# Graph layer on one core: VectorE's finish of the output behind the third unit of a pass, its statistics and first guess behind the twelfth

## The chip, the cores and the metric

The kernel runs on one core of a Trainium2 chip. The metric is device time in microseconds (us), lower is better. A core has five engines that run side by side and meet only at semaphores: TensorE (PE, with weight loads shown apart as PEld), VectorE (DVE), ScalarE (ACT), GpSimd (POOL) and SyncE (SP), which issues the transfers.

## The reference, cut to what matters

```
b, n, d = 128, 64, 128
edge_feat = concat(slots[:, :, None, :], slots[:, None, :, :])        # every pair (i, j) of 64 nodes
edge_out  = mlp(edge_feat, We1, be1, ge, bge, We2, be2)               # linear, layernorm, gelu, linear
messages  = einsum('bij,bijd->bid', adjacency * (1 - eye), edge_out)
delta     = mlp(concat(slots, messages), Wn1, bn1, gn, bgn, Wn2, bn2)
return slots + delta
```

All values are float32. The edge part, 64 x 64 pairs for each of 128 graphs, is nearly all of the work; the node part has one row for each of 128 x 64 nodes.

## The kernel before

Four graphs make a quad, and there are 32 quads. A quad's edges are worked off in 16 units. For unit u, TensorE makes two matmuls into one of three PSUM tiles `up` (`u_product`, L742); VectorE multiplies the 128 x 1024 result by the reciprocal deviations of the layer norm and writes `z` to SBUF (`scale`, L618); ScalarE applies gelu and writes `g` (L493); TensorE sums the eight tiles of the unit, weighted by the adjacency, into `msg` with 16 matmuls (`weighted_sum`, L762). With three `up` tiles, the matmuls of unit u wait until VectorE has scaled unit u - 3 (`z_done`).

The program is one loop of 34 passes, written out for each engine in its own order by hand. Pass k works on the units of quad k. Between the units stand pieces of the node part of quad k - 1 and of the end of quad k - 2, and of the preparation of quads k + 1 and k + 2. On every engine the order is fixed in the code and an instruction that waits holds up all that stand behind it.

TensorE's order in a pass: the units are cut into six runs (units 0-2, 3-5, 6-7, 8-10, 11-13, 14-15). Behind the unit matmuls of each run comes one piece, and then the weighted sums of the run before. Behind run 0 it is `node_output(k - 2)` (L791), the last matmul of the node part, which raises `y_full`. Behind run 1 it is `feature_products(k + 2)` (L705, L706), which writes the same PSUM tile `p` and therefore waits for `out_done` of quad k - 2. Behind run 3 come `node_hidden(k - 1)` (L778, L779) and `variances(k + 2)` (L723), behind run 5 `transpose_n1(k - 1)` (L785), which waits for GpSimd's `n1_done`.

VectorE's small pieces in a pass, with their lines:

- `finish` (L608): waits for `y_full`, adds the residual `xb`, writes `outs` and raises `out_done`. SyncE then stores `outs` (L275), and TensorE may write `p`.
- `node_sum` (L591) reads `p` into `hpre` and raises `h_read`; `variance` (L559) reads the variances of quad k + 2 into `ve`.
- `node_stats` (L596, L597): two bn_stats of `hpre`, raises `stats_done`. `node_mean` (L600, L601): two bn_aggr, which wait for `stats_done` and raise `mv_done`. GpSimd's `normalise` (L401 to L407) waits for `mv_done` and makes `n1`.
- `first_guess` (L565): the first guess `y` of the inverse square root, from `ve`. GpSimd's `newton` (L344 on) waits for it.

In passes 0 and 1 there is no quad k - 2, so no `finish`; in passes 30 and 31 there is no quad k + 2, so none of its preparation; in passes 32 and 33 there are no units.

Of the kernel before, what the change touches and what calls it, by code (L numbers as in the profile page):

```python
# [94 lines left out]
def build(nc, xw, w1_in, w2_in, const_in, select_in, out):  # L95
    ctx = ExitStack()
    with ctx:
# [447 lines left out]
        def _(dve):  # L545
# [8 lines left out]
            def variance(k):  # L554

                dve.wait_ge(v_full, k.count())
                if (k - 1).exists():
                    dve.wait_ge(s_done, (k - 1).count())
                nc.vector.tensor_scalar(ve[:].rearrange("q a j -> q (a j)"), p[:, 256:256 + 2 * N] if k.c else first_v, 0.0, EPS,  # L559
                                        ALU.max, ALU.add).then_inc(ve_done, 1)  # L560

            def first_guess(k):

                dve.wait_ge(ve_done, k.count())
                nc.vector.tensor_scalar(y[:].bitcast(I32), ve[:].bitcast(I32), -0.5, float(RSQRT_MAGIC), ALU.mult,  # L565
                                        ALU.add).then_inc(y_done, 1)
# [19 lines left out]
            def node_sum(k):  # L586
                dve.wait_ge(h_full, k.count())
                dve.wait_ge(vb_done, k.count())
                if (k - 1).exists():
                    dve.wait_ge(n1_done, (k - 1).count())  # L590
                nc.vector.tensor_tensor(hpre[:].rearrange("q a f -> q (a f)"), p[:, 0:256],  # L591
                                        vb[:].rearrange("q a f -> q (a f)"), ALU.add).then_inc(h_read, 1)

            def node_stats(k):
                dve.wait_ge(h_read, k.count())
                nc.vector.bn_stats(stats[:, 0], hpre[:, 0])  # L596
                nc.vector.bn_stats(stats[:, 1], hpre[:, 1]).then_inc(stats_done, 1)  # L597

            def node_mean(k):
                nc.vector.bn_aggr(mv[:, 0], stats[:, 0])  # L600
                nc.vector.bn_aggr(mv[:, 1], stats[:, 1]).then_inc(mv_done, 1)  # L601

            def finish(k):
                dve.wait_ge(y_full, k.count())
                dve.wait_ge(xb_done, k.count())
                if (k - 2).exists():
                    dve.wait_ge(out_stored[k.ring(2)], (k - 2).slot_count(2))
                nc.vector.tensor_tensor(outs[:, k.ring(2)].rearrange("q a f -> q (a f)"), p[:, 0:256],  # L608
                                        xb[:, k.ring(2)].rearrange("q a f -> q (a f)"), ALU.add).then_inc(out_done, 1)

            def scale(k, u):

                dve.wait_ge(u_full, k.unit_count(u))
                if u == 0:
                    dve.wait_ge(r_in[k.ring(2)], k.slot_count(2))
                s, tq = divmod(u, 4)
                rv = rwa[k.ring(2)][:, s, TILES * tq:TILES * (tq + 1)]
                nc.vector.tensor_tensor(z[:, u % Z_RING], up[k.unit(u) % U_RING][:],  # L618
                                        rv.unsqueeze(2).to_broadcast([128, TILES, D]), ALU.mult).then_inc(z_done, 1)
# [52 lines left out]
            def iteration(k):  # L672
                for u in range(UNITS):
                    if k.exists():
                        scale(k, u)
                    if u == 0 and k.c == 0:
                        dve.wait_ge(fold_full, 1)
                        nc.vector.tensor_copy(wc[:], p[:, 0:D])
                        nc.vector.tensor_copy(v_r[:], p[:, D:2 * D]).then_inc(fold_done, 1)
                    if u == 1 and (k - 2).exists():  # L680
                        finish(k - 2)
                    if u == 10:
                        if (k + 2).exists():
                            dve.wait_ge(v_full, (k + 2).count())
                        if (k - 1).exists():
                            node_sum(k - 1)
                        if (k + 2).exists():
                            variance(k + 2)
                        if (k - 1).exists():
                            node_stats(k - 1)  # L690
                    if u == 11:
                        if (k - 1).exists():
                            dve.wait_ge(stats_done, (k - 1).count())
                            node_mean(k - 1)
                        if (k + 2).exists():
                            first_guess(k + 2)

            schedule(iteration)

        @block.tensor  # L700
# [234 lines left out]
```

## Time and profile before

| | us |
|---|---|
| median of 3 runs | 737.57 (737.22 to 738.42) |
| the profiled execution's own time | 738.96 |
| its span in the trace | 736.7 |
| PE busy | 695.7 (94%) |
| DVE busy | 658.8 (89%) |
| ACT busy | 611.1 (83%) |
| POOL busy | 471.3 (64%) |

The granted TensorE clock over the span was 0.985 of full speed. One full pass takes 21.71 us (from 357.25 to 378.96 for pass 15). A row of the timeline gives the start, the time from the first start to the last end, and the engine, line and operation, with the count if several are merged; in brackets stands the idle time of the engine before it, where there was some, and what ended it.

### The profile page before, as it was taken

To read this page: it belongs to the slowest core of one execution; us is meant where nothing else is said; L and a number is where in the kernel's file an instruction comes from. 1 tells how busy PE (TensorE), PEld (TensorE's weight loads), DVE (VectorE), ACT (ScalarE), POOL (GpSimd) and SP (SyncE) were. 2 spreads that over 40 slices of the span, in tenths; PEclk is the share of its full clock that TensorE was granted. 3 is DMA by queue.
4 is the path that set the end of the run, shared out by engine and by line. 5 is a ranking of instruction groups with operands and counts; after the bars stand their busy time and mean duration, and the time that the engine had idled before them with its cause. 6 is when DMAs were issued, how large, how long until landed. Compare 5 with 4: busy or idle time off the path is not lost.

```text
span 736.7 us, 25703 instructions
## 1 busy us (share of the span) xinstructions
PE 695.7 (94%) x10916; PEld 558.5 (76%) x10916; DVE 658.8 (89%) x811; ACT 611.1 (83%) x774; POOL 471.3 (64%) x832
## 2 busy tenths in 40 slices
PE   4499999999999999999999999999999999999995
PEld 3377777778777778787777877778777777787773
DVE  5689999999999999999999999999899989999994
ACT  4488888888888888888888888888888888888893
POOL 4836677666667766667766666776656776666612
PEclk9699999999999999999999999999999999999998
DMA  5857777776766876677777676687667587766630
GB/s 179 183 135 153 153 166 169 173 172 149 159 153 153 184 173 158 141 160 162 167 177 168 153 157 150 159 181 175 155 143 166 133 187 174 169 148 138 148 71 15
DMA packets 176306, 114.39 MB, mean 155 GB/s; under 512 B 54848, under 2 KB 165440, under 8 KB 176192
## 3 DMA queue, kind: packets, MB, share of 16 engines
q1 hardware_dynamic: 176192, 112.75, 67.8%
q8 instruction: 86, 1.41, 0.9%
q14 instruction: 28, 0.23, 0.1%
HBM read 81.27 MB, written 31.46 MB: 153 GB/s over the span
## 4 chain that ended last, share of the span: by engine, by line
PE 76%; DVE 17%; issue 4%; DMA 2%; ACT 1%; POOL 0%; SPq 0%; POOLq 0%
PE up L742 29%; PE msg L762 29%; DVE z L618 14%; PE p L723 3%; PE p L705 2%; PE p L706 2%; PE p L778 2%; PE p L779 2%; PE p L712 2%; PE p L710 2%; DVE outs L608 1%; PE p L771 1%; PE p L785 1%; DMA select<-in_pattern 1%; DMA lsta<-store_s 0%
## 5 line engine op out<-in xcount | busy, mean ns | idle before, releaser
L618 DVE TENSOR_TENSOR z<-up,rwa 128x1024 f32<-128x1024 f32 x512 | 599.1, 1218 | 55.3 <-PE up L742 55.3
L493 ACT ACTIVATE g<-z 128x1024 f32<-128x1024 f32 x512 | 539.9, 1062 | 101.9 <-DVE z L618 87.5
L742 PE MATMUL up<-gmov,lsta 114*128 114x512 f32 x1024 | 302.1, 421 | 21.6 <-DVE z L618 13.0
L762 PE MATMUL msg<-g,wsel 128*32 128x129 f32 x8192 | 267.1, 276 | 1.4 <-ACT ms L475 0.7
L742 PEld LDWEIGHTS up<-gmov,lsta 114*128 114x128 f32 x1024 | 182.7, 196 | 96.7 <-issue 41.2
L762 PEld LDWEIGHTS msg<-g,wsel 128*32 128x32 f32 x8192 | 214.0, 110 | 35.6 <-issue 22.2
L401 POOL TENSOR_TENSOR vpe<-mv,eps 128x2 f32<-128x2 f32 x32 | 6.3, 197 | 182.1 <-DVE mv L601 182.1
L345 POOL TENSOR_TENSOR nt<-nt,ve 128x128 f32<-128x128 f32 x93 | 43.0, 462 | 7.3
L329 POOL TENSOR_TENSOR ab_hl<-ab,ab_hl 128x512 fp32r<-128x512 f32 x32 | 41.5, 1297 | 2.6
L346 POOL TENSOR_TENSOR nt<-newton_c,nt 128x128 f32<-128x128 f32 x93 | 37.3, 401 | 7.3
L344 POOL TENSOR_TENSOR nt<-y 128x128 f32<-128x128 f32 x93 | 37.5, 403 | 4.9
L320 POOL TENSOR_TENSOR sq<-abT 128x512 f32<-128x512 f32 x32 | 33.4, 1044 | 9.7 <-ACT abT L455 9.7
L377 POOL TENSOR_TENSOR wsel<-xin,const 128x512 f32<-128x512 f32 x32 | 35.6, 1114 | 0.0
L349 POOL TENSOR_TENSOR y<-y,nt 128x128 f32<-128x128 f32 x62 | 28.8, 464 | 4.8
L364 POOL TENSOR_TENSOR s_hl<-ve,r 128x128 fp32r<-128x128 f32 x64 | 28.4, 466 | 0.0
L705 PE MATMUL p<-xin,w1c 128*128 128x256 f32 x64 | 20.8, 407 | 6.9 <-DVE w_ab L631 5.8
L386 POOL TENSOR_TENSOR vb<-v_r,ms 128x256 f32<-128x256 f32 x32 | 19.7, 616 | 11.7 <-ACT ms L475 11.7
L368 POOL TENSOR_TENSOR s_hl<-std,s_hl 128x256 fp32r<-128x256 f32 x32 | 23.7, 740 | 4.6
L327 POOL CAST ab_hl<-ab 128x512 fp32r<-128x512 f32 x32 | 19.7, 616 | 10.2 <-ACT ab L461 10.2
L778 PE MATMUL p<-wc,mT 128*128 128x128 f32 x128 | 24.8, 275 | 0.6 <-ACT mT L481 0.6
L389 POOL TENSOR_TENSOR vb<-vb,w 128x256 f32<-128x256 f32 x32 | 23.6, 737 | 2.5
L779 PE MATMUL p<-w_h,xin 128*128 128x128 f32 x128 | 24.7, 275 | 0.0
(107 smaller groups left out, 677.0 us busy)
## 6 DMA issues: line engine op xcount, KB each, us to landing
gmov<-store_ab SPq DMA_DIRECT2D x64, 512.0 KB, 5.4
xin<-in_xw SPq DMA_DIRECT2D x32, 576.0 KB, 7.0
store_ab<-ab_hl SPq DMA_DIRECT2D x32, 512.0 KB, 3.8
gmov<-store_ab SPq DMA_DIRECT2D x64, 256.0 KB, 5.8
store_s<-s_hl SPq DMA_DIRECT2D x32, 256.0 KB, 2.6
lsta<-store_s SPq DMA_DIRECT2D x128, 64.0 KB
out_x<-outs SPq DMA_DIRECT2D x32, 128.0 KB, 4.5
store_r<-rT SPq DMA_DIRECT2D x32, 64.0 KB, 1.8
```

What stands on the lines that cost most here:

```text
L329: nc.gpsimd.tensor_tensor(ab_hl[:, :, :, 1], ab[:], ab_hl[:, :, :, 0].bitcast(F32), ALU.subtract).then_inc(lo_done, 1)
L344: step(nc.gpsimd.tensor_tensor(nt[:, 0], y[:], y[:], ALU.mult))
L345: step(nc.gpsimd.tensor_tensor(nt[:, 1], nt[:, 0], ve[:], ALU.mult))
L346: step(nc.gpsimd.tensor_tensor(nt[:, 0], newton_c[:, n:n + 1].unsqueeze(2).to_broadcast([128, 2, N]), nt[:, 1], ALU.subtract))
L377: nc.gpsimd.tensor_tensor(wsel[k.ring(2)][:, :, 0:4].rearrange("q (a t) p -> q a t p", a=2), w.unsqueeze(3).to_broadcast([128, 2, 64, 4]), ...
L493: nc.scalar.activation(g[:, slot, :, 0:D], z[:, slot], ACT.Gelu).then_inc(g_done, 1)
L618: nc.vector.tensor_tensor(z[:, u % Z_RING], up[k.unit(u) % U_RING][:], rv.unsqueeze(2).to_broadcast([128, TILES, D]), ALU.mult).then_inc(z ...
L705: nc.tensor.matmul(p[:, 0:256], w1c[:, 0], xT, start=True, stop=True)
L742: last = nc.tensor.matmul(up[n % U_RING][:, 4 * par:4 * par + 4, :].rearrange("q t f -> q (t f)"), selector[:, h], gmov[pair][0:K_ROWS, 2 ...
L762: last = nc.tensor.matmul(msg[32 * c:32 * c + 32, 0:D + 1], ws[:, at0:at0 + 32], g[:, u % Z_RING, tile, 0:D + 1], start=(u % 8 == 0 and tl ...
L778: nc.tensor.matmul(o, mT[:, a], wc[:], start=True, stop=False)
L779: last = nc.tensor.matmul(o, xin[:, k.ring(X_RING), a, XT:XT + 128], w_h[:], start=False, stop=True)
```

## The change

Three instructions' places move on VectorE, and nothing else does; no instruction is added or removed and the other engines' programs are the same, row for row.

```diff
-                    if u == 1 and (k - 2).exists():
+                    if u == 2 and (k - 2).exists():
                         finish(k - 2)
                     if u == 10:
...
                         if (k + 2).exists():
                             variance(k + 2)
+                    if u == 11:
                         if (k - 1).exists():
                             node_stats(k - 1)
-                    if u == 11:
+                        if (k + 2).exists():
+                            first_guess(k + 2)
                         if (k - 1).exists():
                             dve.wait_ge(stats_done, (k - 1).count())
                             node_mean(k - 1)
-                        if (k + 2).exists():
-                            first_guess(k + 2)
```

VectorE's program around the beginning of a pass and its eleventh unit, before the change; the row that waits for `r_in0` is unit 0 of a pass, the x4 ahead of it are units 12 to 15 of the pass before, and `outs` is the finish:

```order
L618 TENSOR_TENSOR z<-up,rwa 128x1024 [waits u_full] x4
L618 TENSOR_TENSOR z<-up,rwa 128x1024 [waits r_in0,u_full]
L618 TENSOR_TENSOR z<-up,rwa 128x1024 [waits u_full]
L608 TENSOR_TENSOR outs<-p,xb 128x256 [waits out_stored0,xb_done,y_full]
L618 TENSOR_TENSOR z<-up,rwa 128x1024 [waits u_full] x9
```

The same place after the change:

```order
L618 TENSOR_TENSOR z<-up,rwa 128x1024 [waits u_full] x4
L618 TENSOR_TENSOR z<-up,rwa 128x1024 [waits r_in0,u_full]
L618 TENSOR_TENSOR z<-up,rwa 128x1024 [waits u_full] x2
L608 TENSOR_TENSOR outs<-p,xb 128x256 [waits out_stored0,xb_done,y_full]
L618 TENSOR_TENSOR z<-up,rwa 128x1024 [waits u_full] x8
```

The finish has changed places with the scaling of unit 2. The second place is VectorE's program around unit 11 (the single `z` row between the small ones), before the change:

```order
L591 TENSOR_TENSOR hpre<-p,vb 128x256 [waits vb_done,n1_done,h_full,v_full]
L559 TENSOR_SCALAR ve<-p 128x128 [waits s_done,v_full]
L596 BN_STATS stats<-hpre 128x6 [waits h_read]
L597 BN_STATS stats<-hpre 128x6
L618 TENSOR_TENSOR z<-up,rwa 128x1024 [waits u_full]
L600 BN_AGGR mv<-stats 128x2 [waits stats_done]
L601 BN_AGGR mv<-stats 128x2
L565 TENSOR_SCALAR y<-ve 128x128 [waits ve_done]
L618 TENSOR_TENSOR z<-up,rwa 128x1024 [waits u_full] x4
```

And after the change:

```order
L591 TENSOR_TENSOR hpre<-p,vb 128x256 [waits vb_done,n1_done,h_full,v_full]
L559 TENSOR_SCALAR ve<-p 128x128 [waits s_done,v_full]
L618 TENSOR_TENSOR z<-up,rwa 128x1024 [waits u_full]
L596 BN_STATS stats<-hpre 128x6 [waits h_read]
L597 BN_STATS stats<-hpre 128x6
L565 TENSOR_SCALAR y<-ve 128x128 [waits ve_done]
L600 BN_AGGR mv<-stats 128x2 [waits stats_done]
L601 BN_AGGR mv<-stats 128x2
L618 TENSOR_TENSOR z<-up,rwa 128x1024 [waits u_full] x4
```

The two bn_stats stand behind unit 11 instead of ahead of it, and the first guess stands between them and the two bn_aggr.

## Rows read from the trace of the kernel before

**Rows 1.** The page: busy time, share of the span and instructions of each engine.

```profile
PE 695.7 (94%) x10916; PEld 558.5 (76%) x10916; DVE 658.8 (89%) x811; ACT 611.1 (83%) x774; POOL 471.3 (64%) x832
```

**Rows 2.** Waits, whole trace: engine, line, releaser, us in total, times, longest.

```profile
DVE z L618 <- PE up L742: 55.3, 124, 2.1
...
PE up L742 <- DVE z L618: 13.0, 33, 1.2
```

**Rows 3.** Chain of work that ended last, pass 15: start, us, what.

```profile
359.60 0.33 DVE outs L608
```

**Rows 4.** Timeline of VectorE, pass 15: units 0 and 1, finish, units 2 and 3.

```profile
357.25 2.36 DVE L618 TENSOR_TENSOR z<-up,rwa 128x1024 f32<-128x1024 f32 x2 [0.46 <-PE up L742]
359.52 0.41 DVE L608 TENSOR_TENSOR outs<-p,xb 128x256 f32<-128x256 f32 x1
359.85 2.35 DVE L618 TENSOR_TENSOR z<-up,rwa 128x1024 f32<-128x1024 f32 x2
```

**Rows 5.** Timeline of TensorE, pass 15: run 0; unit 5; first feature weights.

```profile
356.47 1.67 PE L742 MATMUL up<-gmov,lsta 114*128 114x512 f32 x6
...
361.12 0.74 PE L742 MATMUL up<-gmov,lsta 114*128 114x512 f32 x2 [0.37 <-DVE z L618]
...
361.47 0.42 PEld L705 LDWEIGHTS p<-xin,w1c 128*128 128x128 f32 x2
```

**Rows 6.** Timeline of VectorE, pass 15: around unit 11, to pass 16.

```profile
371.75 0.28 DVE L596 BATCH_NORM_STATS2 stats<-hpre 128x6 f32<-128x128 f32 x1
371.95 0.28 DVE L597 BATCH_NORM_STATS2 stats<-hpre 128x6 f32<-128x128 f32 x1
372.18 1.22 DVE L618 TENSOR_TENSOR z<-up,rwa 128x1024 f32<-128x1024 f32 x1
373.32 0.17 DVE L600 BATCH_NORM_AGGREGATE mv<-stats 128x2 f32<-128x6 f32 x1
...
373.58 2.35 DVE L618 TENSOR_TENSOR z<-up,rwa 128x1024 f32<-128x1024 f32 x2
376.15 2.36 DVE L618 TENSOR_TENSOR z<-up,rwa 128x1024 f32<-128x1024 f32 x2 [0.21 <-PE up L742]
378.96 1.23 DVE L618 TENSOR_TENSOR z<-up,rwa 128x1024 f32<-128x1024 f32 x1 [0.46 <-PE up L742]
```

**Rows 7.** Timeline of TensorE, pass 15: units 11, 12; n1's transposes' weights; weighted sums.

```profile
371.40 1.21 PE L742 MATMUL up<-gmov,lsta 114*128 114x512 f32 x4
...
376.19 0.37 PEld L785 LDWEIGHTS p<-const,n 128*128 128x128 f32 x2
...
376.73 1.53 PE L762 MATMUL msg<-g,wsel 128*32 128x129 f32 x48
```

**Rows 8.** Timelines of ScalarE (units 12, 13) and GpSimd (normalise), pass 15.

```profile
374.87 2.16 ACT L493 ACTIVATE g<-z 128x1024 f32<-128x1024 f32 x2
...
373.64 0.20 POOL L401 TENSOR_TENSOR vpe<-mv,eps 128x2 f32<-128x2 f32 x1 [5.66 <-DVE mv L601]
...
374.69 0.61 POOL L407 TENSOR_TENSOR n<-hpre,rstd 128x256 f32<-128x256 f32 x1
```

**Rows 9.** Timelines of pass 1, which has no finish: VectorE, then TensorE's unit 5.

```profile
53.40 6.88 DVE L618 TENSOR_TENSOR z<-up,rwa 128x1024 f32<-128x1024 f32 x6 [0.24 <-PE up L742]
...
74.75 2.36 DVE L618 TENSOR_TENSOR z<-up,rwa 128x1024 f32<-128x1024 f32 x2 [0.45 <-PE up L742]
...
56.94 0.73 PE L742 MATMUL up<-gmov,lsta 114*128 114x512 f32 x2 [0.39 <-DVE z L618]
```

**Rows 10.** Timeline ahead of the loop: one VectorE form twice, and GpSimd.

```profile
15.17 1.14 DVE L574 TENSOR_TENSOR nt<-nt,ve 128x128 f32<-128x128 f32 x1
...
17.77 0.29 DVE L574 TENSOR_TENSOR nt<-nt,ve 128x128 f32<-128x128 f32 x1
...
15.12 1.04 POOL L320 TENSOR_TENSOR sq<-abT 128x512 f32<-128x512 f32 x1 [1.49 <-ACT abT L455]
```

**Rows 11.** Timeline of VectorE, pass 30: units 8 to 10.

```profile
693.93 3.49 DVE L618 TENSOR_TENSOR z<-up,rwa 128x1024 f32<-128x1024 f32 x3 [0.25 <-PE up L742]
```

## The prediction

> **What bounds the kernel now.** I read the busy shares first, then the waits, then the chain, then one pass engine by engine. The shares leave it open: TensorE 94%, VectorE 89% [rows 1]. The waits settle which of the two leads. VectorE waited for TensorE's unit matmuls 124 times, 55.3 us in all, about four times in each of 32 passes. TensorE waited for VectorE 33 times, 13.0 us: about once a pass [rows 2]. So nearly everywhere VectorE is the one that has time to spare, and there is one place in a pass where TensorE stands still.
>
> Pass 15 shows the place. TensorE idles 0.37 us ahead of unit 5's matmuls, which start at 361.12 [rows 5]. Unit 5 needs the PSUM tile of unit 2. VectorE starts unit 0 at 357.25, after a wait for TensorE, unit 1 some 1.13 later (two units in a row take 2.35, one 1.22), the finish at 359.52, and unit 2 at 359.85 [rows 4]; its scaling takes 1.22 [rows 6] and ends at 361.07, 0.05 ahead of TensorE's start. The chain of work that ended last lies on TensorE for nearly all of the pass, leaves it for VectorE's units 0, 1 and 2 here, and has the finish as a link of 0.33 us among them [rows 3]. So a pass is this loop: TensorE makes unit 0, VectorE does units 0, 1, finish, 2, TensorE does unit 5 and then all the rest without a wait until unit 0 of the next pass. What is taken out between units 0 and 2 shortens the pass, as far as TensorE can start earlier.
>
> **The change, part by part.** *The finish behind unit 2.* Count from unit 0's scaling at 357.25, which still waits for TensorE. Unit 2 takes the finish's place, 359.52, 0.33 earlier (359.85 - 359.52). It ends at 360.74, and TensorE starts unit 5 at 360.79 instead of 361.12. Could TensorE be the limit before that? It idled 0.37 and gains 0.33, so 0.04 of idle time stays. The finish now starts one unit later, at 359.52 + 1.13 = 360.65, and unit 3 starts where it did, 0.33 behind it, at 360.98 (two units from 359.85 end at 362.20, less 1.22). So VectorE's order from unit 3 on stands still while TensorE comes 0.33 earlier, and VectorE waits later in the pass for TensorE, at units 6 and 8, give this back.
>
> There is one new danger: TensorE's feature products, right behind unit 5, wait for the finish. Their weights were loaded at 361.47 [rows 5], 0.35 behind unit 5, so they are due at 361.14. The finish ends at 360.65 + 0.41 = 361.06, and with the 0.05 of the release it lets them go at 361.11: 0.03 ahead of time, which is nothing to rely on. No row shows a wait of TensorE for the finish. The bounds: nothing is lost if the release takes the 0.05 that unit 5's took; if it takes three times that, as a bound, 0.07 is lost, and I carry 0.1 a pass as the far end. I take nothing, as 0.05 is what the same pair of engines shows at unit 5. SyncE's store of `outs` starts 1.1 later, and what stands behind it on SyncE waits for GpSimd's products of much later in the pass, so this costs nothing.
>
> Pass 1 is the same code with no finish, and shows what is left: six units run through from 53.40, and unit 5's matmuls start at 56.94, 3.54 behind unit 0's scaling [rows 9]. In pass 15 that was 3.87, and I expect 360.79 - 357.25 = 3.54. Pass 1 lasted 74.75 - 53.40 = 21.35 against 21.71 in pass 15 [rows 6, 9], 0.36 less. It lacks `node_output` as well, which stands before unit 5 and so inside the time that VectorE takes anyway. So this bounds the gain from above at 0.36, and the link of the finish gives 0.33.
>
> *The statistics behind unit 11.* They no longer delay unit 11's scaling, but that gains nothing: it starts 0.78 behind the first matmul of its run (371.40 to 372.18) [rows 6, 7], and unit 0, for which VectorE demonstrably waited, also starts 0.78 behind its run (356.47 to 357.25) [rows 4, 5]. Unit 11 is scaled as soon as it is there. With TensorE 0.33 earlier it starts at 371.85. Behind it now stand two bn_stats, the guess and two bn_aggr: 1.14 for the unit (372.18 to 373.32), 0.20 and 0.20 for the statistics (371.75 to 371.95), and 0.26 for the other three (373.32 to 373.58), together 1.80, so unit 12 starts at 373.65. That is 0.07 later than now, and 0.40 behind a pass that has moved by 0.33. The wait of bn_aggr on `stats_done` is covered by the guess, but for some hundredths. Who feels the 0.40?
>
> - VectorE itself: it idles 0.21 ahead of unit 14 and 0.46 ahead of the next unit 0 [rows 6], 0.67 in all, so the next pass starts on time with 0.27 to spare.
> - ScalarE's gelu of unit 13 ends at 377.03 now [rows 8] and at 377.10 then. TensorE's weighted sums of units 11 to 13, 48 matmuls from 376.73 [rows 7], start at 376.40; the third unit's sixteen come two thirds of 1.53 later, at 377.42. Spare 0.27 after 0.05 for the release.
> - GpSimd's normalise starts 0.32 behind the first bn_aggr. That one starts at the latest where the three begin plus their 0.26, 373.65, so n1, which ends at 375.30 now [rows 8], ends by 375.63. TensorE loads the weights for its transposes at 376.19 - 0.33 = 375.86 [rows 7]. Spare about 0.2.
>
> So the second part costs nothing and brings nothing, but it uses up cover: each of the three has only some 0.2 to 0.3 left.
>
> One thing more could hold the moved operations: a multiply of two SBUF tiles took 1.14 us when it started beside a GpSimd operation that ended at 16.16, and 0.29 when it did not [rows 10]. The first guess reads and writes SBUF alone and moves, but GpSimd has idled 5.66 us when bn_aggr releases it [rows 8], so there is nothing beside it in either place. The Trainium skill (SBUF — State Buffer, Terms) says that VectorE and GpSimd share one port pair that is locked for a whole instruction, and that the loser is blocked fully; the row ahead of the loop agrees. By that rule alone, with a GpSimd operation beside it, the guess would be held for as long as that runs.
>
> *The sum.* Passes 2 to 29 have a finish and are of full length: 28. In passes 30 and 31 VectorE has no preparation to make TensorE busy, and it waits only 0.25 in mid-pass [rows 11]; moving its instructions about gives 0 to 0.25, and the bn_aggr's wait takes some of that. I take 0. In passes 32 and 33 there are no units, and the order is as before. 28 x 0.33 = 9.2 us. The profiled execution's 738.96 would become 729.7; it lies 1.4 above the median of the runs, 737.57, which becomes 728.3.
>
> **The rivals.** *The finish now holds TensorE.* If `out_done` comes late, part of the 0.33 comes back in front of the feature products. For it: a margin of 0.03. Against it: the delay would be the excess alone. At 0.1 a pass the time is 728.3 + 2.8 = 731.1; at 0.2, 733.9.
>
> *Nothing changes, as VectorE is the bound.* VectorE's work, 658.8 us, stays the same and only its order changes. If its own work set the pass, the time would stay at 737.6. Against it: its four waits a pass, and pass 1. The Trainium skill (Perfetto Trace Analysis, Identifying the Most-Contended Engine) would judge by occupancy for VectorE and by weight-load time for TensorE and then optimise the fullest engine. By that rule it is VectorE with 89% against 76%, and moving instructions on it would give nothing; the waits of this trace say otherwise.
>
> *Slower: the stretch behind unit 11 grows.* If guess or statistics are held there, units 12 and 13 come late, then gelu 13, then TensorE's weighted sums. The first 0.27 is covered and 0.33 was gained, so it decides from 0.60 us more than the 1.80 worked out. With one operation held as the multiply ahead of the loop (1.14 - 0.29 = 0.85), TensorE would wait 0.58 a pass, net 0.25 worse: 28 x 0.25 = 7.0, 744.6. Against it: GpSimd is idle then, and the same five operations take 0.66 together today.
>
> **How the numbers follow.** The forecast, 728.3, has 0.83, with pass 1's 0.36 (28 x 0.36 = 10.1, 727.5) and a loss of up to 0.1 a pass (731.1) inside it. The finish holding TensorE by more than that has 0.08, no change 0.05, slower 0.04. Single runs lay 0.35 below and 0.85 above their median, so the range is 726.9 to 732.0. A change of 0.2%, 1.5 us, is about what can be told from none. Faster 0.91, same 0.05, slower 0.04.
>
> **What would show it.** Right: unit 0 to unit 5 is 3.54 in every pass from 2 on, TensorE's wait there falls to some 0.04, a full pass takes 21.38, unit 11 still starts 0.78 behind its run, and unit 12 stands 1.80 behind unit 11. Wrong: a wait of the feature products for `outs`, of the weighted sums for `g`, or of the n1 transposes for GpSimd in each pass; or passes of 21.71 still, with the idle time elsewhere.

## The result, and the profile after

The changed kernel took 729.49 us (median of 4 runs, 729.32 to 730.09) against 738.0 us (4 runs, 737.22 to 739.41): a ratio of 0.9884, 95% interval 0.9867 to 0.9901. The forecast was 728.3 on a median of 737.57, a ratio of 0.9874. The profiled execution went from 738.96 to 729.32, its span from 736.7 to 727.1, 9.6 us less. One of the ten executions of filler_u11 in the table below took 3681.48 us, at a granted clock of 1.0; its ratio there is of the other nine, whose median is 734.83.

The page after, in the same columns as [rows 1], and the shares of the span that each engine has in the chain of work that ended last, after and then before:

```profile
PE 695.6 (96%) x10916; PEld 557.6 (77%) x10916; DVE 657.3 (90%) x811; ACT 604.0 (83%) x774; POOL 470.0 (65%) x832
...
PE 82%; DVE 13%; DMA 2%; issue 2%; ACT 1%; POOL 0%; SPq 0%; POOLq 0%
```

```profile
PE 76%; DVE 17%; issue 4%; DMA 2%; ACT 1%; POOL 0%; SPq 0%; POOLq 0%
```

TensorE's work is the same to a tenth of a per cent, and the time in which it stood still in each pass is gone. The waits, in the columns of [rows 2]:

```profile
DVE z L618 <- PE up L742: 44.1, 96, 1.8
...
PE up L742 <- DVE z L618: 1.3, 2, 0.9
```

TensorE's 33 waits of 13.0 us [rows 2] have become 2, both ahead of pass 2. The beginning of pass 15 on VectorE, which answers to [rows 4]:

```profile
352.02 3.49 DVE L618 TENSOR_TENSOR z<-up,rwa 128x1024 f32<-128x1024 f32 x3 [0.37 <-PE up L742]
355.42 0.42 DVE L608 TENSOR_TENSOR outs<-p,xb 128x256 f32<-128x256 f32 x1
355.75 1.22 DVE L618 TENSOR_TENSOR z<-up,rwa 128x1024 f32<-128x1024 f32 x1
```

Units 0, 1 and 2 now run through, and the finish comes behind them. TensorE at the same place, its matmuls and then its weight loads, which answers to [rows 5]:

```profile
355.56 0.74 PE L742 MATMUL up<-gmov,lsta 114*128 114x512 f32 x2
356.15 0.60 PE L705 MATMUL p<-xin,w1c 128*128 128x256 f32 x2
...
357.10 0.65 PE L762 MATMUL msg<-g,wsel 128*32 128x129 f32 x16
```

```profile
355.92 0.42 PEld L705 LDWEIGHTS p<-xin,w1c 128*128 128x128 f32 x2
```

Unit 5 starts 355.56 - 352.02 = 3.54 behind unit 0's scaling, where it was 3.87, and the row names no idle time (the trace has 0.04 to 0.06 there in passes 2 to 29). The stretch around unit 11 on VectorE, which answers to [rows 6]:

```profile
366.61 1.22 DVE L618 TENSOR_TENSOR z<-up,rwa 128x1024 f32<-128x1024 f32 x1 [0.34 <-PE up L742]
367.75 0.28 DVE L596 BATCH_NORM_STATS2 stats<-hpre 128x6 f32<-128x128 f32 x1
367.95 0.27 DVE L597 BATCH_NORM_STATS2 stats<-hpre 128x6 f32<-128x128 f32 x1
368.15 0.21 DVE L565 TENSOR_SCALAR y<-ve 128x128 int32<-128x128 int32 x1
368.27 0.18 DVE L600 BATCH_NORM_AGGREGATE mv<-stats 128x2 f32<-128x6 f32 x1
368.36 0.15 DVE L601 BATCH_NORM_AGGREGATE mv<-stats 128x2 f32<-128x6 f32 x1
368.43 4.59 DVE L618 TENSOR_TENSOR z<-up,rwa 128x1024 f32<-128x1024 f32 x4
373.41 1.23 DVE L618 TENSOR_TENSOR z<-up,rwa 128x1024 f32<-128x1024 f32 x1 [0.40 <-PE up L742]
```

Without the statistics ahead of it, VectorE idles 0.34 and unit 11 is scaled no sooner: it waits for TensorE. Unit 12 stands 368.43 - 366.61 = 1.82 behind it (1.41 before). The wait ahead of unit 14 is gone, and of the 0.46 ahead of the next pass about 0.40 is left. The pass took 373.41 - 352.02 = 21.39.

### The profile page after: what moved, and what is told of

Same layout as the page of the kernel before. It is cut to its first block, busy times and chain, and to the rows that moved or that the text cites. A ratio compares the mean times of both kernels' runs of the same rounds, so it can differ in the third digit from the quotient of the medians.

```text
span 727.1 us, 25703 instructions
## 1 busy us (share of the span) xinstructions
PE 695.6 (96%) x10916; PEld 557.6 (77%) x10916; DVE 657.3 (90%) x811; ACT 604.0 (83%) x774; POOL 470.0 (65%) x832
## 3 DMA queue, kind: packets, MB, share of 16 engines
q8 instruction: 86, 1.41, 0.9%
## 4 chain that ended last, share of the span: by engine, by line
PE 82%; DVE 13%; DMA 2%; issue 2%; ACT 1%; POOL 0%; SPq 0%; POOLq 0%
PE up L742 33%; PE msg L762 30%; DVE z L618 11%; PE p L723 4%; PE p L705 2%; PE p L706 2%; PE p L778 2%; PE p L779 2%; PE p L712 2%; PE p L710 2%; PE p L785 1%; PE p L791 1%; PE p L771 1%; DMA select<-in_pattern 1%; ACT g L493 1%
## 5 line engine op out<-in xcount | busy, mean ns | idle before, releaser
L705 PE MATMUL p<-xin,w1c 128*128 128x256 f32 x64 | 20.8, 408 | 6.9 <-DVE w_ab L631 5.8
```

Of the source, the lines that this page charges most:

```text
L705: nc.tensor.matmul(p[:, 0:256], w1c[:, 0], xT, start=True, stop=True)
```

## The experiments

Four instructions move, in two groups: the finish, and the two bn_stats with the first guess. My theory: a pass is TensorE's loop, closed through VectorE's units 0 to 2, so only the finish's move counts, 0.33 us in each of 28 passes; the statistics' move is worth nothing; and the finish now stands where `out_done` is just in time for TensorE's feature products. The rival: VectorE, the busier engine by occupancy, sets the pass, so that its order or its total work counts wherever it stands. "Pass" in the table is the median distance from unit 0's scaling to the next pass's, passes 2 to 29, from the starts in each trace, one execution of each kernel. Each ratio is to runs of the kernel before on the same occasion, whose medians were 738.0 for changed; 738.57 for finish_only, stats_only, filler_ahead and filler_behind; 737.69 for finish_u3, stats_u12 and filler_u11; and 738.59 for the rest.

| kernel | us (median) | ratio to before, 95% interval | pass, us |
|---|---|---|---|
| before | 738.0 | 1 | 21.71 |
| changed | 729.49 | 0.9884 (0.9867 to 0.9901) | 21.38 |
| changed_b | 728.55 | 0.9867 (0.9852 to 0.9881) | 21.38 |
| finish_only | 728.61 | 0.9867 (0.9848 to 0.9886) | 21.38 |
| finish_only_b | 729.2 | 0.9872 (0.985 to 0.9894) | 21.38 |
| stats_only | 738.12 | 0.9996 (0.998 to 1.0012) | 21.71 |
| filler_half | 729.29 | 0.9869 (0.9854 to 0.9884) | 21.43 |
| filler_ahead | 735.08 | 0.9946 (0.9926 to 0.9966) | 21.60 |
| filler_behind | 733.03 | 0.9923 (0.9903 to 0.9944) | 21.49 |
| filler_u11 | 734.9 | 0.9959 (0.9946 to 0.9972) | 21.61 |
| finish_u3 | 757.45 | 1.0262 (1.0238 to 1.0287) | 22.37 |
| stats_u12 | 750.55 | 1.0171 (1.0144 to 1.0198) | 22.10 |

### The two halves apart

finish_only, an edit of the kernel before:

```diff
-                    if u == 1 and (k - 2).exists():
+                    if u == 2 and (k - 2).exists():
                         finish(k - 2)
```

> Only the finish moves behind unit 2; statistics and guess stay where they were. If the whole gain is the 0.33 us that the finish had between units 0 and 2 of a pass (TensorE's loop): the same time as the changed kernel, about 729.5, ratio to before 0.988, full passes of 21.38, TensorE's wait at unit 5 about 0.04. If the statistics' move has a share (VectorE's order as such): between the two kernels, 731 to 737.

stats_only, an edit of the changed kernel:

```diff
-                    if u == 2 and (k - 2).exists():
+                    if u == 1 and (k - 2).exists():
                         finish(k - 2)
```

> Only the statistics and the first guess move; the finish stays behind unit 1. If TensorE's loop sets the pass: no change, 738, ratio 1.000, passes of 21.71, TensorE's wait at unit 5 still 0.37, unit 11 still 0.78 behind its matmuls. If VectorE's work ahead of unit 11 was part of the bound: faster by up to 0.4 us in each of 28 passes, 727 to 737.

The finish alone gives the whole gain, the statistics alone give 0.9996. In finish_only's waits TensorE's 33 are down to 3:

```profile
PE up L742 <- DVE z L618: 1.8, 3, 1.0
```

In stats_only they are still there, at their old length:

```profile
PE up L742 <- DVE z L618: 12.4, 32, 0.9
```

And stats_only shows why its half is idle: VectorE now waits ahead of unit 11, as long as in the changed kernel.

```profile
371.34 1.23 DVE L618 TENSOR_TENSOR z<-up,rwa 128x1024 f32<-128x1024 f32 x1 [0.34 <-PE up L742]
```

Since 728.61 and 729.49 came from different occasions, both kernels ran once more side by side.

> The finish alone moved, once more, beside the changed kernel on one chip. If the statistics' move is worth nothing in either direction: the same ratio as the changed kernel within 0.2%, about 0.987.

> The changed kernel itself beside it: ratio about 0.988. If the statistics' move costs something that the first comparison (728.6 against 729.5 on different occasions) hints at: 0.1% or more above the finish alone.

They gave 0.9872 and 0.9867, with intervals that lie over each other almost wholly, and the same passes. No cost and no gain of the statistics' move can be told.

### How late the finish may be

A filler was put into the changed kernel: two bn_stats of a constant row, 0.39 us, whose result nobody uses. filler_ahead:

```diff
+            def filler():
+                for a in range(2):
+                    nc.vector.bn_stats(pad[:, a], be1_r)
...
                     if u == 2 and (k - 2).exists():
+                        filler()
                         finish(k - 2)
```

> The changed kernel with two more bn_stats (0.40 us, of a constant row, result unused) between unit 2 and the finish. If the finish is now just in time for TensorE's feature products (0.03 us to spare): out_done is 0.40 later, the feature products wait about 0.37 in each of 28 passes, 10.4 us, 740, and all of the gain is lost again. If the finish has real slack there: 729.5 to 732, as with the filler behind it. If VectorE's total work is the bound: 28 x 0.40 = 11.2 slower here and with the filler behind the finish alike.

filler_behind has the same call on the other side:

```diff
                     if u == 2 and (k - 2).exists():
                         finish(k - 2)
+                        filler()
```

> The same two bn_stats behind the finish instead: the same work for VectorE, but out_done is on time. If TensorE's loop is the bound and VectorE has time to spare: units 3 to 5 come 0.40 later, VectorE takes it from its waits at units 6 and 8, and only the weighted sum of unit 5 may wait for its gelu by some 0.08: 0 to 2.3 us slower, 729.5 to 732. If VectorE's total work is the bound: 11.2 us slower, 741.

The same work cost 0.11 a pass behind the finish and 0.22 ahead of it. So VectorE's total work isn't the bound of these passes, which would have cost 0.39 both times, and the rival falls for them. Pass 30 is the counter-test: there the quad k + 2 is missing and TensorE has less to do, and from unit 0 to unit 0 it took 20.45 with filler_ahead, 20.49 with filler_behind and 20.46 with filler_u11, against 20.09, so nearly the whole filler counts where VectorE's own work sets the pass.

Behind the finish I had expected at most 0.08, and 732 us. The 0.11 is lost where it was foretold: unit 5's weighted sums wait for its gelu.

```profile
363.75 0.38 PEld L768 LDWEIGHTS msg<-g,wsel 128*32 128x32 f32 x16 [0.20 <-ACT g L494]
```

Ahead of the finish I had expected 0.37, and 740 us. The wait itself is about as I worked it out, 28 times 0.40 (the feature products are L711 in this kernel):

```profile
PEld p L711 <- DVE outs L613: 11.3, 28, 0.4
```

What I had overlooked stands in TensorE's rows, matmuls, then weights, of pass 15 of filler_ahead:

```profile
358.36 0.74 PE L748 MATMUL up<-gmov,lsta 114*128 114x512 f32 x2
359.08 0.70 PE L711 MATMUL p<-xin,w1c 128*128 128x256 f32 x2
...
360.14 0.98 PE L768 MATMUL msg<-g,wsel 128*32 128x129 f32 x28
```

```profile
359.07 0.30 PEld L711 LDWEIGHTS p<-xin,w1c 128*128 128x128 f32 x2 [0.40 <-DVE outs L613]
```

In the changed kernel the weights went in at 355.92 and the matmul came at 356.15, 0.23 later, behind unit 5's. Held, weights and matmul start together, at 359.07 and 359.08. The weights are 0.71 behind unit 5 instead of 0.36, but the matmul is only 0.72 instead of 0.59: the first 0.23 of the delay costs nothing. The weighted sums follow 1.78 behind unit 5 instead of 1.54, so another 0.11 is lost in the pair of matmuls that starts together with its weights (1.06 from L711 to the sums, against 0.95 from L705). 0.13 + 0.11 = 0.24 was lost, and the pass grew by 0.22. The Trainium skill (Perfetto Trace Analysis, Tensor Engine Instruction (MATMUL, LD_WEIGHTS)) says that TensorE can pull weight loads ahead of matmuls in flight. The trace of the changed kernel agrees: L705's weights go in at 355.92, while unit 5's matmuls run from 355.56 to 356.30.

To test this, filler_half has one bn_stats instead of two, so that the wait stays inside the 0.23; the edit is against filler_ahead:

```diff
             def filler():
-                for a in range(2):
-                    nc.vector.bn_stats(pad[:, a], be1_r)
+                nc.vector.bn_stats(pad[:, 0], be1_r)
```

> The changed kernel with one bn_stats (0.20 us) between unit 2 and the finish, half of the filler that cost 0.23 a pass. If a held matmul starts together with its weights, so that the first 0.23 of a late out_done is covered by the weight load and only a restart of about 0.1 is paid: out_done is 0.17 too late for the weights, the wait of L705's weights is about 0.17 a pass, and a pass is 0 to 0.11 longer than 21.38: 729 to 732. If every hundredth of the wait counts, as the prediction's bound had it: 0.17 a pass, 4.8 us, 734.

The weights waited 28 times (the feature products are L710 here), 0.21 each by the waits' sum of 5.9 us, and the pass grew by 0.05 only, within the 0 to 0.11 of this reading:

```profile
PEld p L710 <- DVE outs L612: 5.9, 28, 0.2
```

Its rows of pass 15, with unit 5 at 355.52 and the weights of the feature products at 356.05:

```profile
356.10 0.64 PE L710 MATMUL p<-xin,w1c 128*128 128x256 f32 x2
...
357.11 1.09 PE L767 MATMUL msg<-g,wsel 128*32 128x129 f32 x32
```

The weights are 0.53 behind unit 5 instead of 0.36, but the matmul is 0.58 behind it, no later than the 0.59 of the changed kernel. The sums follow at 1.59 instead of 1.54: the 0.05 is lost in the pair alone.

finish_u3 goes the other way, far beyond the cover:

```diff
-                    if u == 2 and (k - 2).exists():
+                    if u == 3 and (k - 2).exists():
                         finish(k - 2)
```

> The changed kernel with the finish one unit later still, behind unit 3. If out_done holds TensorE's feature products: it comes 1.13 us later, 0.03 of which is covered, so they wait 1.1 in each of 28 passes, 31 us, about 760, and the wait stands in the rows as L705 for DVE outs. If later is simply better or indifferent: 729 or below.

757.45, and a pass of 22.37, 0.99 longer. Its waits, of the weights and of the matmul:

```profile
PEld p L705 <- DVE outs L608: 32.2, 28, 1.2
...
PE p L705 <- DVE outs L608: 20.2, 28, 0.7
```

The weights wait 1.15 each time. In pass 15 unit 5 starts at 370.25 and they go in at 371.71, 1.46 behind it instead of 0.36: 1.10 later. Less the cover of 0.23 and with the restart of 0.11 that gives 0.98. So behind unit 2 is the only place of the three that fits: behind unit 1 it delays unit 2's PSUM tile, behind unit 3 it delays the feature products.

### How late the statistics may be

stats_u12 puts statistics, guess and bn_aggr one unit later:

```diff
-                    if u == 11:
+                    if u == 12:
                         if (k - 1).exists():
                             node_stats(k - 1)
```

> The changed kernel with statistics, guess and bn_aggr one unit later, behind unit 12. If n1 has the 0.2 to 0.4 us to spare that was worked out: normalise comes about 1.1 later, TensorE's transposes of n1 wait 0.7 to 0.9 in each of 30 passes, 21 to 27 us slower, 750 to 757. If the statistics are off the path altogether: 729.5.

The pass grew by 0.72, within the range of the expectation. The first row is GpSimd's n1, the others TensorE's transposes of it and their weights:

```profile
380.80 0.61 POOL L407 TENSOR_TENSOR n<-hpre,rstd 128x256 f32<-128x256 f32 x1
```

```profile
381.56 0.41 PE L785 MATMUL p<-const,n 128*128 128x128 f32 x2 [0.52 <-POOL n L407]
```

```profile
381.53 0.20 PEld L785 LDWEIGHTS p<-const,n 128*128 128x128 f32 x2 [0.92 <-issue]
```

In the changed kernel n1 ends at 369.64 + 0.61 = 370.25, and the weights of the transposes go in at 370.60, 0.35 behind it. Here n1 ends at 381.41 and the held weights go in at 381.53 (the view puts their idle time down to issue, the matmul's to n1). So 0.12 of that is the release, the time from the end of one engine's instruction to the start of another's that waits for it, and 0.23 is spare by the weights. The matmul comes at 370.83 in the changed kernel, 0.23 behind its weights, and here 0.03 behind them, as at the feature products. By the pass the cover was 0.41: the first bn_aggr came 1.13 later (2.79 behind unit 11 instead of 1.66), and 0.72 was lost. That the statistics may be moved by one unit, and not by two, rests on this.

filler_u11 delays unit 12 and what follows, but not the bn_aggr:

```diff
                         if (k - 1).exists():
                             dve.wait_ge(stats_done, (k - 1).count())
                             node_mean(k - 1)
+                            filler()
```

> The changed kernel with the two extra bn_stats behind the bn_aggr, so that unit 12 and all behind it come 0.40 us later while mv is on time. If the spare times that were worked out hold (0.27 at the gelu of unit 13, 0.37 on VectorE ahead of the next unit 0): TensorE's weighted sum of unit 13 waits about 0.13 to 0.18 a pass, 3.6 to 5 us, 733 to 734.5. If VectorE sets the pass: 11.2 us, 741. If there is more cover: 729.5.

734.9, and 0.23 a pass, more than the 0.13 to 0.18 expected. ScalarE's gelu of units 12 and 13, and TensorE's weights of the sums, of which the last sixteen belong to unit 13 (L768 is the sums' line here):

```profile
372.76 2.19 ACT L494 ACTIVATE g<-z 128x1024 f32<-128x1024 f32 x2 [0.64 <-DVE z L623]
```

```profile
373.87 0.82 PEld L768 LDWEIGHTS msg<-g,wsel 128*32 128x32 f32 x32 [0.17 <-ACT g L494]
375.00 0.38 PEld L768 LDWEIGHTS msg<-g,wsel 128*32 128x32 f32 x16 [0.31 <-ACT g L494]
```

The gelu ends at 374.95, the sums go on at 375.00. It is the place that was foretold, but less of the delay was covered: unit 12 came 0.37 later (2.19 behind unit 11 instead of 1.82), the pass lost 0.23, so some 0.14 was covered and not 0.27.

## Why the prediction was right, point by point

- *The bound and the place.* Right for the full passes, 2 to 29. The wait that the change takes away was TensorE's only one that the view names in a full pass, and finish_only against stats_only shows that the gain hangs on it alone.
- *The finish behind unit 2, 0.33 a pass.* Right: 3.54 from unit 0 to unit 5, and passes of 21.38 against 21.71. 28 x 0.33 = 9.2 was forecast; passes 2 to 29 together are 9.1 shorter, and the profiled spans 9.6. The medians show 8.5 in the first comparison and 10.0 in the last (738.59 to 728.55), about the spread of single runs.
- *Passes 30 and 31 gain nothing.* Right for pass 30: 20.09 from unit 0 to unit 0 in both traces, though TensorE's wait of 0.37 at unit 5 is gone there too. The fillers show why: there VectorE's work sets the pass. Pass 31 was not measured by itself.
- *`out_done` 0.03 ahead of the weights.* Right as a time: the finish ends at 355.84, the release of 0.05 makes 355.89, the weights go in at 355.92. In the median of passes 2 to 29 the margin is half of that: the weights go in 0.068 behind the finish's end, against 0.054 in filler_ahead and finish_u3, where the finish holds them. What I made of it was off: "0.1 a pass as the far end" and the rival that grows with every hundredth priced the wait of the weights, where the matmul's counts, and this has 0.23 more. The rival was further away than its chance of 0.08 said.
- *The statistics behind unit 11 bring and cost nothing.* Right, with unit 11 0.77 behind its matmuls (365.84 to 366.61 in the trace) and 1.82 instead of 1.80 to unit 12. Of the three covers, VectorE's own was larger than the 0.27 forecast: 0.40 is left in pass 15, as without the wait ahead of unit 14 units 12 to 15 take 4.59 instead of 4.93. GpSimd's "about 0.2" agrees with the 0.23 by the weights, but the matmul's part was left out, and 0.41 was covered. The gelu's 0.27 was mis-sized: the sums of unit 13 were put two thirds of the way into a group of 1.53, while in filler_u11 the first 32 weights take 0.82, so that the third unit's are wanted that much behind the first; 0.14 was covered.
- *The range.* Its low end doesn't follow from its terms: 727.5 less 0.35 is 727.1, not 726.9. Nothing hangs on it.
- *Occupancy as a guide.* The Trainium skill (Perfetto Trace Analysis, Identifying the Most-Contended Engine) has the engine with the highest occupancy optimised first, TensorE being judged by MFU and the busy share of its weight loads. By occupancy and weight loads that would be VectorE here, 89% against 76%. That moving instructions on it would then give nothing was my own addition; the section doesn't say so. In the full passes the waits decided: VectorE's work stayed the same and the time fell by 1.2%, and 0.39 us more work for VectorE in each pass cost 0.11.
- *The slower rival* did not come about: the five operations behind unit 11 took what they take elsewhere. Whether GpSimd can hold one of them was not tried, as GpSimd idles there (5.34 us before it is released).

## What to carry to other kernels

Ask of each engine who waits for it at the end of a ring (tiles that are used in turn), not only which is fullest: a 0.33 us instruction cost 0.33 us a pass because it stood ahead of a unit whose tile, one of a ring of three, another engine was waiting for, and nothing one unit later. Where VectorE's own work set the pass, the same move brought nothing. When moving such an instruction back, find its own reader first: the window between "too early for the ring" and "too late for the reader" was one unit wide here, with 0.01 to 0.03 us to spare by the weights and 0.23 us more by the matmul. A move that uses up spare time shows no cost until the next one needs it, so note what is left (here 0.14 us at a gelu and 0.41 us at GpSimd's n1).

## What the runs showed of the hardware that was not expected

In these kernels a matmul whose weights were held started together with its weight load (0 to 0.06 us behind it) instead of 0.23 us behind it, so a wait of 0.21 us on the weights lengthened a pass by 0.05 us, one of 0.40 by 0.22 and one of 1.15 by 0.99. The pair of 128x256 matmuls that started so took 1.06 us instead of 0.95 in filler_ahead and finish_u3, and 1.01 in filler_half, where the matmul was no later than in the changed kernel.
